# The gates' activation of layer 0: two feature blocks at a time instead of one

## The diff under test

Square, tanh, `gelu_inner` and `gelu_outer` work on a pair of blocks (2048 columns) instead of on one block (1024 columns). `inner` and `tanhg` are no longer two buffers of one block but one buffer of two. The places in ScalarE's and VectorE's programs move: ScalarE squares after the copies of both blocks; VectorE's first `gelu_inner` stands between the two groups of weighings in every pass, and its second after the weighings; the copies out of PSUM stay one block each. TensorE waits for the pair in place of the block.

```diff
# SyncE
-            sp.wait_ge(S["act8_ready"], 4)
+            sp.wait_ge(S["act8_ready"], 2)
# ScalarE, layer0
                     nc.scalar.copy(gcp[:, q], ps[:, 2:4, :]).then_inc(S["gate_copied"], 1)
                     nc.scalar.copy(ucp[:, q], ps[:, 4:6, :]).then_inc(S["up_copied"], 1)
-                    act.wait_ge(S["gate_copied"], i + 1)
-                    if q >= 2:
-                        act.wait_ge(S["tanh_ready"], i - 1)
-                    nc.scalar.activation(inner[:, q % 2], gcp[:, q], ACT.Square).then_inc(S["sq_ready"], 1)
-
-                def tanh(q):
-                    i = n * 4 + q
+
+                def square(p):
+                    i = n * 2 + p
+                    act.wait_ge(S["gate_copied"], 2 * i + 2)
+                    if p:
+                        act.wait_ge(S["tanh_ready"], i)
+                    nc.scalar.activation(inner, gcp[:, 2 * p:2 * p + 2], ACT.Square).then_inc(S["sq_ready"], 1)
+
+                def tanh(p):
+                    i = n * 2 + p
                     act.wait_ge(S["inner_ready"], i + 1)
-                    if q >= 2:
-                        act.wait_ge(S["act8_ready"], i - 1)
-                    nc.scalar.activation(tanhg[:, q % 2], inner[:, q % 2], ACT.Tanh).then_inc(S["tanh_ready"], 1)
+                    if p:
+                        act.wait_ge(S["act8_ready"], i)
+                    nc.scalar.activation(tanhg, inner, ACT.Tanh).then_inc(S["tanh_ready"], 1)
...
                 copies(0)
                 copies(1)
+                square(0)
                 prep(GU)
+                prep(GU + 1)
                 tanh(0)
-                prep(GU + 1)
-                tanh(1)
                 prep(GU + 2)
                 copies(2)
                 prep(GU + 3)
                 act.wait_ge(S["comb_done"], 8 * n + 8)
                 nc.scalar.copy(combT, ps[:, 6:8, :]).then_inc(S["combT_ready"], 1)
                 copies(3)
+                square(1)
                 prep(WD, WD + 1)
-                tanh(2)
-                tanh(3)
+                tanh(1)
# VectorE, layer0
-                def gelu_inner(q):
+                def gelu_inner(p):
-                    dve.wait_ge(S["sq_ready"], n * 4 + q + 1)
-                    t = inner[:, q % 2]
-                    linked(v.tensor_tensor(t, t, gcp[:, q], ALU.mult))
+                    dve.wait_ge(S["sq_ready"], n * 2 + p + 1)
+                    t, gates = inner, gcp[:, 2 * p:2 * p + 2]
+                    linked(v.tensor_tensor(t, t, gates, ALU.mult))
                     linked(v.tensor_scalar(t, t, GELU_C, None, ALU.mult))
-                    linked(v.tensor_tensor(t, t, gcp[:, q], ALU.add))
+                    linked(v.tensor_tensor(t, t, gates, ALU.add))
                     v.tensor_scalar(t, t, GELU_S, None, ALU.mult).then_inc(S["inner_ready"], 1)
+                def gelu_outer(p):
+                    dve.wait_ge(S["tanh_ready"], n * 2 + p + 1)
+                    t = tanhg
+                    linked(v.tensor_scalar(t, t, 1.0, 0.5, ALU.add, ALU.mult))
+                    linked(v.tensor_tensor(t, t, gcp[:, 2 * p:2 * p + 2], ALU.mult))
+                    linked(v.tensor_tensor(t, t, ucp[:, 2 * p:2 * p + 2], ALU.mult))
+                    v.tensor_copy(act8[:, 4 * p:4 * p + 4].rearrange("p k n -> p (k n)"), t.rearrange("p b g n -> p (b g n)"), saturate=True) \
+                        .then_inc(S["act8_ready"], 1)
...
-                if prev is not None:
-                    gelu_inner(0)
-                    output(0)
+                output(0)
...
-                    gelu_inner(0)
                 output(1)
                 prep(GU, GU + 1)
                 for j in range(4):
                     weigh(j)
                 prep(GU + 2)
-                gelu_inner(1)
+                gelu_inner(0)
                 for j in range(4, 8):
                     weigh(j)
                 prep(GU + 3)
-                gelu_outer(0, 1)
+                gelu_outer(0)
                 prep(WD, WD + 1)
-                gelu_inner(2)
-                gelu_inner(3)
+                gelu_inner(1)
                 prep(WD + 2)
                 dve.wait_ge(S["y1_ready"], n + 1)
                 v.tensor_tensor(xg[:, c], xg[:, c], token_major_all(6), ALU.add).then_inc(S["y1_added"], 1)
                 output(2)
-                gelu_outer(2)
-                gelu_outer(3)
+                gelu_outer(1)
# TensorE, layer0
                 for q in range(4):
-                    pe.wait_ge(S["act8_ready"], n * 4 + q + 1)
+                    pe.wait_ge(S["act8_ready"], n * 2 + q // 2 + 1)
```

## The program it belongs to

```python
xn = _layernorm(x)
# feed-forward of layer 0, in fp8 with bf16 results
gate = qdot(xn, w_gating[0])            # 256 -> 1024 features
up = qdot(xn, w_gating[1])
ffn = qdot(gelu_tanh(gate) * up, w_linear)   # 1024 -> 256
# linear attention of layer 0 with 4 memory banks
q = elu(xn @ Wq.T) + 1
attn = sum_over_banks(weight * (q @ memory) / clip(q @ memory_norm)) @ Wo.T
x = x + attn + ffn
# then layer 1: latent attention (causal, 16 heads) and a feed-forward with experts
```

## Baseline

| what | before |
|---|---|
| time, median of 3 runs | 1053.96 us (1053.06 to 1055.84) |
| the profiled execution's own time | 1052.98 us |
| span of the profiled execution | 1051.1 us |
| mean granted TensorE clock | 0.974 |
| PE busy | 939.0 us (89%) |
| DVE (VectorE) busy | 817.5 us (78%) |
| ACT (ScalarE) busy | 568.3 us (54%) |
| POOL (GpSimd) busy | 192.7 us (18%) |
| chain that ended last | PE 62%, DVE 23%, issue 6%, ACT 6% |

### Its profile

How to read it: one execution, slowest core, us unless ns; L and a number is a source line. 1 busy time by engine, 2 the same in 40 slices (tenths; PEclk the granted TensorE clock), 3 DMA queues, 4 the chain that set the end, 5 groups by cost and what they waited for, 6 DMA issues and landing times.

```text
span 1051.1 us, 24118 instructions
## 1 busy us (share of the span) xinstructions
PE 939.0 (89%) x8766; PEld 605.0 (58%) x8890; DVE 817.5 (78%) x1708; ACT 568.3 (54%) x1114; POOL 192.7 (18%) x248
## 2 busy tenths in 40 slices
PE   3797998998979989999989699799897998999998
PEld 1355555675555446666655454466554545666666
DVE  4787688775875998989858758877586598898993
ACT  1342345675513567777765134567541256777773
POOL 1420033331000321111110003333100031111110
PEclk9798999999989999999999899999998999999999
DMA  9303000000010000000000100000000000000000
GB/s 329 146 2 139 1 1 2 1 0 1 1 41 1 1 1 2 0 0 0 1 1 1 41 1 1 2 1 0 2 1 21 2 1 2 2 0 0 0 1 21
DMA packets 12581, 20.16 MB, mean 19 GB/s; under 512 B 1709, under 2 KB 10909, under 8 KB 12005
## 3 DMA queue, kind: packets, MB, share of 16 engines
q1 hardware_dynamic: 11716, 17.84, 4.9%
q10 hardware_dynamic: 800, 1.45, 0.4%
HBM read 17.19 MB, written 2.10 MB: 18 GB/s over the span
## 4 chain that ended last, share of the span: by engine, by line
PE 62%; DVE 23%; issue 6%; ACT 6%; POOL 2%; DMA 1%; ACTq 0%; POOLq 0%; DVEq 0%; another core or an unknown queue 0%
PE ps L1565 6%; PE ps L1555 6%; PE ps L1556 5%; PE ps L1536 5%; PE ps L1554 4%; PE ps L1231 4%; PE ps L1232 4%; PE ps L1233 4%; PE ps L1584 3%; PE ps L1583 3%; PE ps L1585 3%; DVE arena L1057 2%; PE ps L1305 2%; PE ps L1291 2%; PE ps L1387 1%
## 5 line engine op out<-in xcount | busy, mean ns | idle before, releaser
L1092 DVE TENSOR_REDUCE pm<-ps 128x1 f32<-128x512 f32 (+3 forms) x384 | 206.6, 551 | 53.3 <-PE ps L1539 29.9
L652 ACT ACTIVATE arena<-ps 128x512 bf16<-128x512 f32 (+1 forms) x352 | 183.3, 521 | 115.7 <-PE ps L1565 110.8
L1106 DVE TENSOR_TENSOR arena<-ps,arena 128x512 bf16<-128x512 f32 (+1 forms) x352 | 204.3, 588 | 16.0 <-ACT ps L653 13.9
L653 ACT ACTIVATE ps<-ps 128x512 f32<-128x512 f32 (+1 forms) x352 | 181.8, 517 | 0.0
L1583 PE MATMUL ps<-LAT,arena 128*128 128x65 bf16 x1152 | 141.3, 193 | 2.0 <-DVE arena L1106 1.9
L1584 PE MATMUL ps<-LAT,arena 128*128 128x64 bf16 x1152 | 142.0, 195 | 0.0
L1585 PE MATMUL ps<-LAT,arena 128*128 128x65 bf16 x1152 | 140.4, 191 | 0.0
L1555 PE MATMUL ps<-arena,KTH 128*128 (+4 forms) x384 | 125.5, 327 | 4.3 <-DVE arena L1106 0.2
L1556 PE MATMUL ps<-arena,KTL 128*128 (+4 forms) x382 | 124.6, 326 | 0.0
L1565 PE MATMUL ps<-maxd,onesb 128*128 128x512 bf16 (+3 forms) x382 | 119.7, 327 | 5.2 <-POOL maxd L437 4.3
L1584 PEld LDWEIGHTS ps<-LAT,arena 128*128 128x128 bf16 x1152 | 107.9, 97 | 22.1
(11 more groups left out here) (247 smaller groups left out, 2028.6 us busy)
## 6 DMA issues: line engine op xcount, KB each, us to landing
xg<-x_dram SPq DMA_DIRECT2D x4, 512.0 KB, 4.1
arena<-wg_dram SPq DMA_DIRECT2D x1, 2048.0 KB, 13.7
arena<-wqT_dram SPq DMA_DIRECT2D x1, 2048.0 KB, 10.7
arena<-wo_dram SPq DMA_DIRECT2D x1, 2048.0 KB, 10.8
out_dram<-xg SPq DMA_DIRECT2D x4, 512.0 KB, 3.0
arena<-wgu_dram SPq DMA_DIRECT2D x1, 1376.0 KB, 13.2
const<-const_dram ACTq DMA_DIRECT2D x1, 1088.0 KB, 12.3
arena<-wl_dram SPq DMA_DIRECT2D x1, 1024.0 KB, 17.0
```

What stands on the lines that cost most here:

```text
L652: nc.scalar.activation(PH[:, p, cols], s, ACT.Exp)
L653: nc.scalar.activation(s, s, ACT.Exp).then_inc(S["ph_ready"], 1)
L1092: v.tensor_reduce(pm[:, par, j:j + 1], ps[:, bank, 0:w], AX.X, ALU.max, negate=True) \
L1106: v.tensor_tensor(PL[:, p, cols], ps[:, score_bank(c, u), cols], PH[:, p, cols], ALU.subtract) \
```

## A guess before measuring

The prediction took layer 0's chain of waits through the activation as the bound: +5.6 us a pass, 17 us for three, plus 3 us for the first, sum +20 us, rounded down to 1073 us, between 1064 and 1080.

## Measured

Change in run time: +1.1%.

| what | before | after |
|---|---|---|
| time, median | 1053.68 us (4 runs, 1053.06 to 1055.84) | 1065.14 us (4 runs, 1062.14 to 1069.28) |
| ratio to before, 95% interval | | 1.0108 [1.0070, 1.0145] |
| profiled execution's own time | 1052.98 us | 1064.68 us |
| span | 1051.1 us | 1062.9 us |
| mean granted TensorE clock | 0.974 | 0.963 |

The account below looks back on a forecast made before the run.

Parts of the forecast that it names:

- The chain goes through the activation, so each pass passes its loss on to the end: Layer 0, run once for each of four chunks: whatever the chain of waits through the activation gains or loses reaches the end.
- First half +1.4 us: Between the two groups of weighings, VectorE's work grows from 2.25 to 4.2 us; minus 0.5 us, second weighings come 1.4 us later.
- Second half: square +1.0, polynomial +1.9: Blocks 2 and 3, behind the last copy: square and polynomial now cover both blocks, adding 1.0 and 1.9 us a pass.
- tanh +0.6, outer product -0.3: Second half: 2.1 us tanh only partly hidden, +0.6 us; outer product in four wide operations 4.7 us against 5.0, -0.3 us.
- TensorE's remaining products +1.0: End of second half: block 2's eight products are left too, where only block 3's stood; about +1.0 us a pass.
- +5.6 us a pass, +17 for three: First half's +1.4 us and second half's +4.2 us make +5.6 us a pass, 17 us for three passes.
- The first pass +3 us: First pass: weight preparation stands between the same steps and hides some of the wait, so only +3 us.
- The way to the other side, fixed time per operation: Mostly fixed operation time: sixteen VectorE and eight ScalarE operations fewer save 1 to 2 us a pass; about 1049 us; faster 0.04.

## Afterwards

### Why the prediction was right in direction and off in one term

The main cause of the slower time is that the second pair's square, polynomial and last products all begin only when both blocks are there, behind the last copy out of PSUM. In the second pass that made 0.9, 1.6 and 1.6 of the 5.1 us lost. Over the passes 2 to 4 the change lost 15.4 us; with the second pair alone taken together it was 10.3 us, with the first pair alone 3.2 us. (The clock of TensorE's last products makes most of the difference to 15.4.) The whole kernel took 1065.03 us (ratio 1.0098) with the second pair alone and 1056.29 us (ratio 1.0001) with the first pair alone. The first of these is as slow as the whole change (1.0108) only because the change got back in its first pass what it lost more in the others.

The prediction summed to +20 us, and the span grew by 11.8 us. Of the 8.2 us between them the first pass makes 7.6 (+3 expected, -4.6 found) and the passes 2 to 4 make 1.6 (17 against 15.4); the rest of the kernel, 1.0 us longer, goes the other way.

- *The chain goes through the activation, so each pass passes its loss on to the end.* Right: the passes 2 to 4 grew by 5.1, 4.8 and 5.6 us, 15.4 us together, of which the first pass gave 4.6 back; the span grew by 11.8 us.
- *First half +1.4 us: the wide polynomial between the weighings.* Right, 1.1 us measured. The wide polynomial took 3.9 us, not 4.2: 2048 columns took 1.22 and 0.69 us. With only the first pair wide, passes 2 to 4 were 0.7, 1.1 and 1.4 us longer.
- *Second half: square +1.0, polynomial +1.9.* Measured +0.9 and +1.6. With both done block by block again, passes 2 to 4 were 2.6, 2.0 and 3.2 us shorter than in the change, and the kernel took 1062.12 us against 1065.14.
- *tanh +0.6, outer product -0.3.* Measured together about 0: VectorE waited 0.52 us for the wide tanh, and the four wide operations took 4.5 us instead of 5.1.
- *TensorE's remaining products +1.0.* Right in kind, mis-sized: +1.6 in the second pass, +1.3 and +1.8 in the other two. The prediction priced eight more products at full clock, though its own row, four in 1.05 us, was at half clock (1.2 GHz): before, the last eight took 1.89 us in the second pass, behind 1.47 us without work, and 1.05 us in the third and fourth. In the change all 16 took 3.46, 2.72 and 3.26 us, behind waits of 3.40, 2.02 and 3.40 us. With the second pair alone wide, the 16 products took 1.92 us in two passes and 3.22 us in the third. With only the outer products of the second pair done block by block again, and TensorE released after each, passes 2 to 4 were 0.9, 0.2 and 1.2 us shorter than in the change.
- *+5.6 us a pass, +17 for three.* Measured +5.1 a pass and +15.4.
- *The first pass +3 us.* This is the step that failed: it ended 4.6 us earlier. The prediction took the first pass for a milder copy of the others. It overlooked that there the change also moves the polynomial of block 0 from ahead of the weight preparation to behind the first weighings. Before, that polynomial held VectorE from 32.2 to 36.8 us (its operations took 1.5 to 2.7 times their usual time there), TensorE waited 5.53 us for the addition behind it, and then ran at half clock for 13 us. With this one move alone, made in the kernel before, it took 1052.80 us against 1055.41 (ratio 0.9971, interval 0.9950 to 0.9993): about 3 us faster.
- *The way to the other side, fixed time per operation.* It exists but is small: 0.15 to 0.17 us of each VectorE operation; and of ScalarE's operations four vanish a pass, not the eight that it counts (16 fewer in the whole kernel). With narrow operations in the places of the wide ones the kernel took 1073.74 us (ratio 1.0191), so the width is worth about 0.8%: its passes 2 to 4 took 58.0 us in the mean, the change's 55.2 and before's 50.0, so 2.8 us were saved where the waiting for pairs cost 8.

The Trainium skill, "VectorE: DVE Perf Modes", section "The TRN2 errata", says that an operation pays a fixed latency once, so that one large tile is cheaper than many small ones. The trace agrees, with 0.15 to 0.17 us an operation, and the page's next section, "The perf-mode tier table", gives 1224 and 693 ns for the two kinds of operation at 2048 columns, where the trace has 1.22 to 1.23 and 0.69 us. What it would save by itself, though, is outweighed here by what the larger tile delays.

What stays open: the clock of the first pass differs between executions of nearly the same instructions, and with it up to 5 us of that pass. So how much of the first pass's 4.6 us in the profiled execution is the order and how much a lucky clock can't be said for it alone; the 3 us of the single move, over ten runs, are the better figure. The profiles of all eight kernels point the same way: block 2's products begin at 54.0 and 55.4 us in the two with the polynomial ahead of the weight preparation, and between 48.4 and 54.9 us in the six with it behind. Nor is it shown that the wait of 5.53 us had brought the half clock behind it: with the polynomial moved and no such wait, the clock was at half from 34 to 42 us too. Why VectorE's operations in the first pass took up to 2.7 times as long (1.86 us for 0.69) was not tried; GpSimd was busy in the same stretch (30 to 38 us: 7.57 of 8 us).

### What to carry to other kernels

Before joining two tiles into one operation, look at what the first tile's work overlaps with. Where the tiles arrive one after the other and the last of them is on the chain, the first one's work moves from beside the chain onto it: here that cost 8 us a pass with narrow operations, of which the wide ones saved not quite 3 us. Where both inputs are already there and nothing waits for the first half, this loss has no place to arise; no run here tried such a case.

Where a change also moves work in a pass that has other work in it, work that pass out by itself. Price TensorE's products behind a wait at both clocks: the same 16 took 1.92 or up to 3.46 us here.

### What the runs showed of the hardware

The granted clock of TensorE over nearly the same instructions differed between executions: 0.85 between 20 and 54 us in the changed kernel's profile, 0.65 in that of the kernel with only the first pair wide, and block 2's products began 5.3 us apart. Ten runs of the latter spread from 1048.5 us (mean clock 0.972) to 1058.0 us (0.961), more than the effects that several of these experiments looked for; lengths of passes from the traces told more than the totals. The Trainium skill, "TensorE: Matmul & The Clock Gate", section "Part 1: The HAM clock gate", says that the number of slow matmuls varies from run to run of one kernel with the phase of the clock gate at its start, and that this costs under 1% of a typical kernel's span. A variation of that size agrees with these runs, which spread by 0.9% (9.5 of 1056 us); that the phase at the start causes it, no run here shows.

Behind a wait the clock was often the lower one. In the profiles of all eight kernels, passes 2 to 4, a run of 16 products with the second matrix (L1366 in the kernel before) took 1.92 us in all 12 cases behind a wait of 0.18 us; behind waits of 1.75 to 4.14 us such a run took anything from 1.92 to 3.59 us, 2.60 to 3.46 us in the five cases behind 3.40 us. So which clock such a run gets can't be told from the length of the wait alone.
